# A macaron block on one core: order of gathers and scatters, start of the passes, and four shared blocks put last

**Profiler page.** How to read it: one execution, slowest core, us unless ns; L and a number is a source line. 1 busy time by engine, 2 the same in 40 slices (tenths; PEclk the granted TensorE clock), 3 DMA queues, 4 the chain that set the end, 5 groups by cost and what they waited for, 6 DMA issues and landing times.

```text
span 920.1 us, 29025 instructions
## 1 busy us (share of the span) xinstructions
PE 812.6 (88%) x9547; PEld 721.7 (78%) x9578; DVE 686.2 (75%) x2142; ACT 545.9 (59%) x1256; POOL 540.4 (59%) x543
## 2 busy tenths in 40 slices
PE   2468899999739999999999999997999999999993
PEld 2345689998738898989867778897898899999772
DVE  6875987787346798888688889887977646666675
ACT  3545566866506777777744566764857666666541
POOL 3577706555774177651548774764060767777775
PEclk9968999999968999999999999998999999999997
DMA  7945434556523555543453344552353676799842
GB/s 219 289 115 130 127 75 122 142 158 155 142 61 107 110 134 127 132 112 98 113 110 83 92 116 102 117 130 81 88 117 106 151 159 154 155 186 198 165 109 83
DMA packets 232793, 118.89 MB, mean 129 GB/s; under 512 B 141583, under 2 KB 223310, under 8 KB 232654
## 3 DMA queue, kind: packets, MB, share of 16 engines
q1 hardware_dynamic: 216270, 83.44, 38.1%
q0 software_dynamic: 16384, 33.59, 15.0%
HBM read 25.99 MB, written 59.51 MB: 93 GB/s over the span
## 4 chain that ended last, share of the span: by engine, by line
PE 64%; DVE 12%; POOL 8%; ACT 8%; issue 7%; DMA 1%; ACTq 0%; POOLq 0%; DVEq 0%
PE yps L677 9%; PE yps L678 9%; PE yps L679 9%; PE hps L655 8%; PE hps L654 8%; PE hps L656 8%; POOL yg L539 4%; ACT xn L759 4%; POOL slots_in L525 4%; PE c L589 3%; PE c L622 3%; DVE gl L1108 3%; ACT g L795 2%; PE yps L669 2%; PE c L582 2%
## 5 line engine op out<-in xcount | busy, mean ns | idle before, releaser
L795 ACT ACTIVATE g<-hps,b1t 128x256 f32<-128x256 f32 (+1 forms) x832 | 349.9, 519 | 105.6 <-PE hps L656 104.2
L525 POOL DMA_INDIRECT slots_in<-xhl,idx x256 | 265.4, 1037 | 242.9 <-DVE idx L969 136.1
L1108 DVE TENSOR_TENSOR gl<-g 128x512 bf16<-128x512 f32 x480 | 316.2, 691 | 110.8 <-ACT g L795 104.5
L677 PE MATMUL yps<-w2h,g 128*128 (+1 forms) x1920 | 339.7, 223 | 25.0 <-DVE gl L1108 24.9
L539 POOL DMA_INDIRECT yg<-slots_out,gix x256 | 266.3, 1040 | 127.5 <-issue 76.5
L679 PE MATMUL yps<-w2h,gl 128*128 (+1 forms) x1920 | 339.2, 223 | 0.0
L678 PE MATMUL yps<-w2l,g 128*128 (+1 forms) x1920 | 339.1, 223 | 0.0
L655 PE MATMUL hps<-xT,w1h 128*128 128x256 bf16 (+1 forms) x832 | 243.6, 293 | 2.1 <-issue 0.5
L656 PE MATMUL hps<-xT,w1l 128*128 128x256 bf16 (+1 forms) x832 | 243.2, 292 | 0.0
L654 PE MATMUL hps<-xT,w1h 128*128 128x256 bf16 (+1 forms) x801 | 231.9, 289 | 2.6 <-issue 2.2
L677 PEld LDWEIGHTS yps<-w2h,g 128*128 128x128 bf16 x1920 | 191.7, 100 | 30.9 <-issue 23.8
(11 more groups left out here) (140 smaller groups left out, 677.0 us busy)
## 6 DMA issues: line engine op xcount, KB each, us to landing
slots_out<-yout SPq DMA_DIRECT2D x88, 256.0 KB
slots_in<-xhl SPq DMA_DIRECT2D x16, 512.0 KB, 3.5
slots_in<-zero SPq DMA_DIRECT2D x54, 128.0 KB
X<-in_L_attn_x_dram SPq DMA_DIRECT2D x8, 512.0 KB, 6.8
wst<-in_L_ffn_w_dram SPq DMA_DIRECT2D x16, 256.0 KB, 4.6
slots_in<-xhl,idx POOLq DMA_INDIRECT x256
yg<-slots_out,gix POOLq DMA_INDIRECT x256
out_dram<-X SPq DMA_DIRECT2D x32, 128.0 KB
```

The lines of the kernel that those rows point to most:

```text
L525: pool.indirect_dma_start(xbuf[:, :], bass.IndirectOffsetOnAxis(idx[:, f % 2, a:a + 1], 0), xhl[:, f % 2, a % TILES, :], None).then_inc(sc ...
L677: pe.matmul(bank[:, t, :], gh, at_expert(w2h, e, cols), start=False, stop=False)
L795: last = act.activation(g32[:, n % 2, j, own], hps[j][:, own], ACT.Gelu, bias=b1t[:, bass.ds(e * HC + j, 1)])
L1108: dve.tensor_tensor(gl[:, g, j, :], g32[:, g, j, :], top_half(g32[:, g, j, :]), ALU.subtract).then_inc(lo_done, 1)
```

**Starting point.**

| what | value |
|---|---|
| median of 3 runs | 917.31 us (916.72 to 917.84) |
| the profiled execution, its time / its span | 921.79 us / 920.1 us |
| TensorE matmul busy | 812.6 us (88%) |
| VectorE / ScalarE / GpSimd busy | 686.2 / 545.9 / 540.4 us |
| matmul busy, 200 to 300 us / 300 to 400 us | 76.38 / 97.09 us |
| granted TensorE clock, the same stretches | 0.86 / 1.00 |
| chunk 6's first scatter (f 1 2) ends on GpSimd | 217.3 us |
| first gather (g 2 0) begins on GpSimd | 246.86 us |
| matmul busy, 880 to 921 us | 24.38 us |

**Reference program.**

```
x = x + 0.5 * ffn(layernorm(x))
x = x + attention(layernorm(x))        # softmax over the keys, 16 heads of 8
x = x + 0.5 * ffn(layernorm(x))

def ffn(x):
    top_w, top_i = top_k(x @ gate_w + gate_b, 2)
    combine = softmax(top_w) placed at top_i
    out = sum over e of combine[:, e] * (gelu(x @ w1[e] + b1[e]) @ w2[e] + b2[e])
    return out + gelu(x @ ws1 + bs1) @ ws2 + bs2
```

**Modification.** SENDS puts the first gather (g 2 0) ahead of chunk 7's scatter (f 1 3). START moves layer number 2 (chunks 0 to 3) from half-steps 48, 60, 72, 84 to 49, 63, 75, 87, and shifts the last combinations by up to 7 half-steps. ORDER puts the last four of the shared blocks of chunks 0 to 3 behind group 5 instead of ahead of group 3. The stores of the output get half-steps of their own.

```diff
-ORDER = (("S", 0, 0, 8), ("R", 0), ("R", 1), ("R", 2), ("S", 1, 0, 8), ("S", 2, 0, 8), ("R", 3), ("R", 4),
-         ("R", 5), ("S", 3, 0, 8))
-START = ((-12, -8, -4, 0), (10, 18, 26, 34), (48, 60, 72, 84), (112, 124, 136, 148), (187, 195, 203, 211), (219, 227, 237, 244))
+ORDER = (("S", 0, 0, 8), ("R", 0), ("R", 1), ("R", 2), ("S", 1, 0, 8), ("S", 2, 0, 4), ("R", 3), ("R", 4),
+         ("R", 5), ("S", 2, 4, 8), ("S", 3, 0, 8))
+START = ((-12, -8, -4, 0), (10, 18, 26, 34), (49, 63, 75, 87), (112, 124, 136, 148), (186, 193, 201, 209), (217, 224, 231, 238))
...
-LAST = dict(combine0=0, combine1=1, store=10)
+LAST = dict(combine0=0, combine1=1)
...
+STORE_AT = ((196, 203, 222, 226), (230, 234, 240, 246))
...
-SENDS = (..., ("f", 1, 2), ("f", 1, 3), ("g", 2, 0),
+SENDS = (..., ("f", 1, 2), ("g", 2, 0), ("f", 1, 3),
...
-                    if "store" in at:
-                        store_chunk(L, s)
+                for L in (4, 5):
+                    for s in range(PER_GROUP):
+                        if STORE_AT[L - 4][s] == h:
+                            store_chunk(L, s)
```

More of the change, by code:

```diff
@@ L61 @@
 BIAS_AT = -10
-SENDS = (("f", 0, 0), ("f", 0, 1), ("f", 0, 2), ("f", 0, 3), ("f", 1, 0), ("f", 1, 1), ("f", 1, 2), ("f", 1, 3), ("g", 2, 0),
+STORE_AT = ((196, 203, 222, 226), (230, 234, 240, 246))
+SENDS = (("f", 0, 0), ("f", 0, 1), ("f", 0, 2), ("f", 0, 3), ("f", 1, 0), ("f", 1, 1), ("f", 1, 2), ("g", 2, 0), ("f", 1, 3),
          ("g", 2, 1), ("g", 2, 2), ("f", 2, 0), ("g", 2, 3), ("f", 2, 1), ("f", 2, 2), ("g", 3, 0), ("f", 2, 3), ("g", 3, 1),
@@ L105, in macaron_block @@
     FIRST_STEP = min(min(START[0]) + PLANS[0]["stats1"], -2 * AHEAD) // 2
-    LAST_STEP = max(TOTAL, (max(START[5]) + LAST["store"]) // 2 + 1)
+    LAST_STEP = max(TOTAL, max(STORE_AT[1]) // 2 + 1)
     with ExitStack() as ctx:
```

**Effect.** Change in run time: -2.5%.

The kernel after takes 894.86 us, median of 4 runs (893.57 to 896.83), against 917.35 us before (916.72 to 917.84): a ratio of 0.9754, 95% interval 0.9731 to 0.9777, so 22.5 us less. The profiled execution took 896.83 us and spans 895.1 us, 25.0 us less than the profiled one of before.

What follows compares the result with a forecast made beforehand. TensorE's own work bounds the span almost everywhere, except where it waits for GpSimd's queue of indirect copies. 917.3 - 22.6 (waits) - 4 (clock) - 6 (end) = 885 us, 886 with small new waits; range 878 to 897.

Steps and rivals of the forecast that it cites:

- The cause of the gain: Near 240 us: gather ahead of chunk 7's scatter removes VectorE's 18.8 and 7.3 us waits and TensorE's 22.6 us loss.
- The clock term: Near 240 us: granted clock, 0.86 there against 1.00 after it, recovers and gives back 3 to 5 us.
- Waits and clock together: Near 240 us: TensorE's 22.6 us of waiting and the 3 to 5 us of clock, together 26 us.
- The fear on the slower side: Chunk 7's rows late for group 2: a whole scatter (21 us) waited at each early-opened group, 920 us; slower 0.02.
- some small new waits: In the shifted passes: small new waits raise the forecast sum from 885 to 886 us.
- The tail: At the end: four shared blocks behind the last routed group let GpSimd's gather stream begin at once, gaining 6 us.
- the first and last terms: First: waits and clock near 240 us, together 26 us; last: gather stream at the end beginning sooner, 6 us.

**Why the prediction was right, and where 9 us of it went.**

**The cause of the gain was named rightly.** The prediction was that GpSimd, which works strictly in order, stood idle for the indices of chunk 7's scatter while the first gather waited behind that scatter, and that putting the gather first would remove both waits at the first combination. With this swap as the only edit the kernel took 890.3 us, against 917.7 us before: 27.5 us. The waits of VectorE, 18.8 and 7.3 us, went, and TensorE's idle time in blocks 26 to 31 fell from 22.6 us to nothing (0.9 us in the kernel after). That is the main cause of the measured 22.5 us.

The Trainium skill, page "Perfetto Trace Analysis", section "Tensor Engine Instruction (MATMUL, LD_WEIGHTS)", says that ScalarE, VectorE and GpSimd work as strict queues. The trace agrees: GpSimd's first gather started at 246.9 us, right behind a scatter whose indices came only at 222.9 us, and at 217.9 us once it stood ahead.

**The clock term was right.** It was put at 3 to 5 us. With the swap alone, where no work is put off, TensorE was busy 41.3 us in blocks 26 to 31 at a granted clock of 1.00, against 46.0 us at 0.83 before, with the same number of matmuls: 4.7 us. Waits and clock together were put at 26 us; the swap alone gave 27.5.

**The fear on the slower side did not come true.** Chunk 7's scatter ended 15 us later, near 261.5 us in place of 246.5, and no wait of that size came: TensorE had 0.9 us of idle time in blocks 26 to 31 of the kernel after, and the one new wait for a gather that the swap alone makes in the middle is 1.4 us.

**The step that failed: the later starts of the passes were taken as nearly free ("some small new waits", 1 us).** The change moves the passes of chunks 0 to 3 from half-steps 48, 60, 72, 84 to 49, 63, 75, 87. With the swap and these starts, and the shared blocks as before, the kernel took 898.8 us, 8.5 us more than with the swap alone (ratios to the kernel before 0.9802 and 0.9707, with intervals that just miss each other). Two more kernels keep everything of the change and start these passes one half-step earlier or one later: both took 891.5 us, against 894.9, and none of their executions was as slow as the quickest of the kernel after, though the intervals of the ratios overlap a little. So it is which half of a step, rather than how late. The trace of before could have warned of it: its passes all start on even half-steps, in the first half of a step, and the change moves every one of these four to an odd one.

What an odd start does is in the traces. ScalarE's order then has a block's eight gelu activations (3.0 us) between the normalised rows and the copy of their transposes, and TensorE waits twice in a short time (1.14 and 0.82 us) in place of once (1.42 us). Behind five of nine such pairs the granted clock fell (0.66 over 5 us in the pair told here), and behind no single wait; the falls are worth 3.4 us in each of the three profiles with odd starts. Over blocks 32 to 60 the kernel after took 3.1 us more than the one that starts a half-step later, and its missing clock there is 3.4 us. That is the best supported part of the loss. The rest of the 8.5 us is not settled: TensorE is also idle 1.8 us longer over these blocks than with the swap alone and busy 3.2 us longer apart from the clock, 1.5 us of which is work put off. Nor is it settled whether the wider spacing has a share. Clock falls come elsewhere too, in kernels with even starts, and one execution in four with the starts 49, 61, 73, 85 took 888.6 us, so the loss isn't in each one.

**The tail was mis-sized: 6 us forecast.** Moving the four shared blocks alone gave 1.8 us (915.9 against 917.7 us, ratio 0.9978, interval 0.9956 to 1.0). That GpSimd's unbroken stream of 128 gathers, and not the wait for the last group, sets the end was right: four blocks, 22 us, were moved and 20 of them bought nothing. But the stream began 4.7 us sooner and not 6, and it took 174.3 us in place of 172.1, so the last combination came only 2.6 us sooner. On top of the odd starts the same move was worth 3.9 us by the medians (898.8 to 894.9 us), but the intervals of these two overlap widely, so 3.9 can't be told from 1.8; the stretch from the last block to the end fell from 15.3 to 10.8 us in the profiles.

**The sum.** 917.4 - 27.5 (gather first) + 8.5 (starts) - 3.9 (shared blocks and tail) gives 894.5 us, against 894.9 measured. The three terms are differences between kernels that lead from one to the other, so they add up by construction and prove nothing further. The forecast of 886 us had the first and last terms at 26 and 6, and 1 us for the second. The whole miss, 9 us, is the starts and 2 us of the tail, less 1 to 2 us by which the first term was too small. It was luck that this error went the other way.

**What to carry to other kernels.**

Where an engine takes its work strictly in order, look for an instruction that waits for something not yet made while a ready one stands behind it; here swapping two groups of 16 copies was worth more than the whole change around it. A shift of a schedule "by one" is not small if it moves work across a fixed neighbour in an engine's order: check on every engine what comes between producer and consumer, and look whether two gaps of TensorE come close to each other. Where a helper engine's stream has no gap left and ends the kernel, starting it sooner buys at most that much (here 4.7 us sooner bought 1.8 to 2.6), and moving TensorE's work past it buys nothing.

**What was not expected of the hardware.**

The granted clock fell behind two short gaps of TensorE close together, and not behind a single longer one. In the kernel after, waits of 1.14 and 0.82 us, 4 us apart, were followed by 5 us at a granted clock of 0.66 (a mix of the levels 2.4 and 1.2 GHz); in the six profiles of kernels that gather first no single wait between 240 and 520 us, up to 2.1 us long, was followed by a fall. Nor does a pair always bring one: five of nine did. It isn't the same in every execution: of the four runs with starts 49, 61, 73, 85 the three at a mean clock of 0.968 took 894.0 to 897.0 us and the one at 0.977 took 888.6 us.

The stream of 128 gathers took 172.1 us before and 174.3 us with four of the shared blocks behind the last group, though it had no gap in either, and 174.1 us in the kernel after; what slowed its copies is open.

GpSimd's row of the last gather in the kernel after ends at 887.6 us, and VectorE could use the data from 889.2 us. The Trainium skill, page "Perfetto Trace Analysis", section "DMA Instruction — SWDGE (GPSIMD)", says that such a row ends when the descriptors are made and not when the data have moved; the 1.6 us here agree with that.
